# A recurrence with routing in its gaps: the first chunks' preparation reordered, routing slots moved next to their counts, logits in another PSUM bank, the last chunk's projection in pieces

**Trace summary.** The page is one execution under the profiler, slowest core; times in us unless marked ns, Lnnn a source line. Parts: engine busy times, 40 slices in busy tenths (PEclk is TensorE's granted clock), DMA queues, the critical chain, the costliest instruction groups (busy, mean ns, idle before and its releaser), DMA issues. The chain is left out here.

```text
span 841.3 us, 14414 instructions
## 1 busy us (share of the span) xinstructions
PE 667.2 (79%) x4659; PEld 521.9 (62%) x4659; DVE 484.8 (58%) x1294; ACT 292.3 (35%) x537; POOL 315.8 (38%) x370
## 2 busy tenths in 40 slices
PE   1887798988627999944659999997997985999970
PEld 1666576766515767733447887886885764677750
DVE  6583496878544644447345656765675554744433
ACT  1341335252001444434214435533542331444430
POOL 0103003033360577756102334332643555264345
PEclk9976898997565999975557979976986856999995
DMA  8799100023021353334566236415150621243329
GB/s 249 243 351 352 41 1 1 1 51 97 8 86 55 120 178 94 103 133 127 60 75 74 40 41 78 58 22 83 37 81 14 172 117 66 80 157 108 106 71 299
DMA packets 68188, 86.91 MB, mean 103 GB/s; under 512 B 8781, under 2 KB 62674, under 8 KB 67252
## 3 DMA queue, kind: packets, MB, share of 16 engines
q1 hardware_dynamic: 61300, 67.80, 34.2%
q0 software_dynamic: 6816, 18.19, 6.1%
HBM read 35.13 MB, written 39.06 MB: 88 GB/s over the span
## 5 line engine op out<-in xcount | busy, mean ns | idle before, releaser
L1217 POOL DMA_INDIRECT back<-f_yout,f_target x78 | 76.8, 985 | 108.3 <-ACT f_yout L1355 78.8
L1272 PE MATMUL bank<-f_wgu,f_xt 128*128 x312 | 111.1, 479 | 3.3 <-ACT f_xt L1340 3.3
L1890 POOL TENSOR_SCALAR_AFFINE_SELECT b_prob<-b_prob 128x512 f32<-128x512 f32 x60 | 38.3, 639 | 123.3 <-ACT b_prob L2123 123.1
L1101 POOL DMA_INDIRECT xs<-xn,f_slots x64 | 64.3, 1004 | 53.1 <-DVE f_cmp L980 19.7
L1417 DVE TENSOR_TENSOR f_hid<-f_act_g,bank 128x176 f32<-128x176 f32 x78 | 26.4, 338 | 96.3 <-ACT f_act_g L1347 92.8
L1294 PE MATMUL bank<-f_wd,f_hT 88*128 x312 | 80.9, 383 | 0.0
L2123 ACT ACTIVATE b_prob<-bank 128x1024 f32<-128x1024 f32 x60 | 61.4, 1024 | 53.7 <-PE bank L1964 53.5
L1272 PEld LDWEIGHTS bank<-f_wgu,f_xt 128*128 128x128 f32 x312 | 58.1, 196 | 30.3 <-issue 8.4
L2180 DVE COPY_PREDICATED bank<-b_later,bank 128x512 f32<-128x512 int32 x60 | 41.6, 693 | 38.2 <-PE bank L1935 30.6
L1294 PEld LDWEIGHTS bank<-f_wd,f_hT 88*128 88x128 f32 x312 | 53.7, 192 | 4.7
L1892 POOL TENSOR_SCALAR_AFFINE_SELECT b_prob<-b_prob 128x512 f32<-128x512 f32 x64 | 41.7, 652 | 33.9 <-ACT b_prob L2120 33.9
(11 more groups left out here) (303 smaller groups left out, 1595.5 us busy)
## 6 DMA issues: line engine op xcount, KB each, us to landing
xs<-xTf SPq DMA_DIRECT2D x8, 2176.0 KB, 19.1
f_xin<-xs SPq DMA_DIRECT2D x78, 136.0 KB, 2.1
f_wgu<-in_wgu SPq DMA_DIRECT2D x4, 1408.0 KB, 14.4
f_wgu<-back SPq DMA_DIRECT2D x8, 512.0 KB, 4.6
b_QS<-b_qh SPq DMA_DIRECT2D x32, 128.0 KB, 4.7
b_KS<-b_kh SPq DMA_DIRECT2D x32, 128.0 KB, 6.4
f_back<-back SPq DMA_DIRECT2D x8, 512.0 KB, 7.4
f_wd<-in_wd SPq DMA_DIRECT2D x4, 968.0 KB
```

Source lines behind the costliest of these rows:

```text
L1101: pool.indirect_dma_start(m.xs, bass.IndirectOffsetOnAxis(m.slots[:, g, c, i:i + 1], 0), xn[:, g * TPC + i], None)\
L1217: pool.indirect_dma_start(m.back, bass.IndirectOffsetOnAxis(target[:, g % AR:g % AR + 1], 0), yout[:, g % YB], None, bounds_check=2 * 2 * ...
L1272: mm = pe.matmul(psG[:, g % 2, 0:2 * FH], xt[:, g % 2, k * P:(k + 1) * P], m.gu[:, k, bass.ds(e, 2 * FH)], start=k == 0, stop=k == KD - 1)
L1890: pool.affine_select(halves_of[:, :, 0], halves_of[:, :, 0], [[0, 4], [-1, P]], ALU.is_gt, 0.0, base=0, channel_multiplier=1)
```

**Starting point.**

| | before |
|---|---|
| median of three runs | 839.12 us (838.83 to 843.97) |
| profiled execution, its own time / its span | 843.07 us / 841.3 us |
| busy share PE / DVE / ACT / POOL | 79% / 58% / 35% / 38% |
| 0 to 41 us: PE busy, granted clock | 19.7 us, 1.00 and 0.95 (two stretches) |
| 41 to 110 us: PE busy, granted clock | 55.6 us of 69, 0.77 |
| 110 to 165 us | 50.1 us of 55, 0.91 |
| 165 to 220 us | 41.6 us of 55, 0.78 |
| 220 to 250 us | 14.1 us of 30, 0.61 |
| experts of the second layer begin | about 258 us |

**Computes.**

```python
def layer_a(h, Wq, Wk, Wv, Wa, Wb, Wg, Wo, conv_q, conv_k, conv_v, rms_w):   # 6 heads of 64
    q, k, v = (causal_depthwise_conv(h @ W, c) for W, c in ((Wq, conv_q), (Wk, conv_k), (Wv, conv_v)))
    theta, psi = q[..., ::2] * inv_freq, k[..., ::2] * inv_freq
    phi = theta - previous(theta)
    alpha, beta = sigmoid(h @ Wa), sigmoid(h @ Wb)
    def step(state, inp):
        th, ps, ph, vt, at, bt = inp
        new = rotate(state, ph) * at[..., None] + bt[..., None] * rotate(vt, ps)
        return new, rotate(new, -th)
    _, out = scan(step, 0, (theta, psi, phi, v, alpha, beta))
    rms = rsqrt(mean(square(out), -1) + EPS)
    return (out * rms * rms_w * silu(h @ Wg)) @ Wo

def ffn(h):                                  # 8 experts, top 2, hidden 176
    probs = softmax(h @ router_w.T); vals, idx = top_k(probs, 2); combine = normalised(vals)
    return sum(combine[:, e] * (silu(gate_e(h)) * up_e(h)) @ down_e.T for e in range(8))

x = x + layer_a(layernorm(x), ...)
x = x + ffn(layernorm(x))
x = x + windowed_attention(layernorm(x), ...)
x = x + ffn(layernorm(x))
```

**Patch.** The weights and frequencies that are scaled first get a semaphore of their own and are loaded ahead of the two tap tables. GpSimd takes four of the eight tap products. ScalarE makes the angle rounding of chunk 0 before the second chunk's copy. Statistics, scaled rows and transposes of chunks 2 and 3 move ahead of the first chunk's convolution on VectorE, and the transposes of chunk 2 ahead of the betas on TensorE. The logits go to unused columns of `psB`, and the wait of the projection for `TAKEN` goes away. In the loop, VectorE works out slots, differences and payload right after the counts, between the two halves of `write`, instead of one iteration later; GpSimd sends six of the eight scatters of a chunk one iteration earlier. In the last chunk the inverse roots are made and spread in two pieces (four heads, two heads), the projection runs in three pieces, with the ranks after the first of them, and GpSimd makes the last statistics after four scatters instead of six.

```diff
...
         def tail_xn_dve(dve, tl, it):
             dve.wait_ge(tl.mv_ready, now(it + tl.turn0, TPC, TPC))
             dve.wait_ge(tl.rstd_ready, now(it + tl.turn0))
-            dve.wait_ge(tl.xT_ready, before(it + tl.turn0))
...
+        scale_in, angle_in, value_in, gate_in = sem("scale_in"), sem("angle_in"), sem("value_in"), sem("gate_in")
...
-        angle_loads = [(wk_raw, t["wk"].rearrange("(k p) m -> p k m", p=P)),
-                       (freq, t["freq"].broadcast_to([P, F])),
-                       (ck_raw, t["ck"].rearrange("(o j) m -> o j m", o=1).broadcast_to([P, TAPS, F])),
+        scale_loads = [(wk_raw, t["wk"].rearrange("(k p) m -> p k m", p=P)),
                        (wq_raw, t["wq"].rearrange("(k p) m -> p k m", p=P)),
+                       (freq, t["freq"].broadcast_to([P, F]))]
+        angle_loads = [(ck_raw, t["ck"].rearrange("(o j) m -> o j m", o=1).broadcast_to([P, TAPS, F])),
                        (cq_raw, t["cq"].rearrange("(o j) m -> o j m", o=1).broadcast_to([P, TAPS, F]))]
...
         SENT_AHEAD = 6
+        LAST_AHEAD = 4
+        LOGITS = slice(2 * NE * TPC, 3 * NE * TPC)
...
-                def rms_spread(it):
...
+                def rms_spread(it, u):
+                    pe.wait_ge(rms_ready, now(it, u + 1, NRMS))
+                    heads = (4, 5, 4, 5) if u else (0, 1, 2, 3)
                     for i in range(TPC):
-                        for u, heads in enumerate(((0, 1, 2, 3), (4, 5, 4, 5))):
...
                     last.then_inc(rb_ready, 1)
...
+                def project_out_by_head(it, g):
+                    pe.wait_ge(o2_ready, now(it, g // 2 + 1, NOUT))
+                    for i in range(TPC):
+                        last = pe.matmul(yT[:, i * D:(i + 1) * D], sq[:, g, i * P:(i + 1) * P], wof[:, g],
+                                         start=g == 0 and i % 2 == 0, stop=g == GT - 1, skip_group_check=True)
+                    if g == GT - 1:
+                        last.then_inc(tl.y_ready, 1)
...
+                first_transposed(2)
...
-                    pe_logits(pe, m, xTf, it, psY[:, 0])
+                    pe_logits(pe, m, xTf, it, psB[:, 0, LOGITS])
                 for it in range(NCH):
                     ahead = it + 1 < NCH
                     if ahead:
                         angles(it + 1, 0)
-                    if it == 0:
-                        first_transposed(2)
                     squares(it)
                     if ahead:
                         angles(it + 1, 1)
...
                         tail_pe(pe, tl, it - 1)
                     if ahead:
                         decays(it + 1)
-                        rms_spread(it)
+                    rms_spread(it, 0)
+                    if ahead:
+                        rms_spread(it, 1)
...
                     if it > 0:
                         routed_logits(it - 1)
-                    if not ahead:
-                        rms_spread(it)
-                    if it > 0:
-                        pe.wait_ge(m.route, routed(0, it - 1, TAKEN))
-                    project_out(it)
-                    if it > 0:
-                        pe_ranks(pe, m, 0, it - 1, psB[:, 0])
                     if ahead:
+                        project_out(it)
+                        if it > 0:
+                            pe_ranks(pe, m, 0, it - 1, psB[:, 0])
                         for i in range(VT, NVG):
                             value_or_gate(it + 1, i)
-                    if it > 0:
-                        pe.wait_ge(m.route, routed(0, it - 1, COPIED))
-                    if ahead:
+                        if it > 0:
+                            pe.wait_ge(m.route, routed(0, it - 1, COPIED))
                         betas(it + 1)
                         alphas(it + 1)
+                    else:
+                        rms_spread(it, 1)
+                        project_out_by_head(it, 0)
+                        pe_ranks(pe, m, 0, it - 1, psB[:, 0])
+                        project_out_by_head(it, 1)
+                        project_out_by_head(it, 2)
                 tail_pe(pe, tl, NCH - 1)
...
+                def angle_weights(u):
...
-                tail_act(act, t0, 1)
+
+                angle_weights(0)
...
                 act.activation(wvh[:], wv_raw, ACT.Copy).then_inc(wvh_done, 1)
+                angle_weights(1)
...
                 act.activation(wgh[:], wg_raw, ACT.Copy).then_inc(wgh_done, 1)
...
                 rounded(0)
+                tail_act(act, t0, 1)
                 sigmoids(0)
                 values_out(0)
                 turns(0)
+                tail_act(act, t0, 2)
                 gates(0)
                 for it in range(NCH):
                     squares(it)
-                    if it == 0:
-                        tail_act(act, t0, 2)
                     means(it)
                     if it + 1 < NCH:
                         rounded(it + 1)
...
-                    if it > 1:
-                        act_tanh(act, m, xn, 0, it - 2)
                     if it + 1 < NCH:
                         sigmoids(it + 1)
                         values_out(it + 1)
                         turns(it + 1)
                         gates(it + 1)
-                act_tanh(act, m, xn, 0, NCH - 2)
+                    if it > 0:
+                        act_tanh(act, m, xn, 0, it - 1)
...
-                tail_pool(pool, t0, 1)
...
+                pool.wait_ge(folded, 2)
+                pool.wait_ge(angle_in, 16 * len(angle_loads))
+                for dst, taps_of, src in ((kq, ck_raw, wk_raw), (qq, cq_raw, wq_raw)):
+                    for k in range(KD):
+                        pool.tensor_tensor(dst[:, k, :, P:2 * P], taps_of[:, :, P:2 * P],
+                                           src[:, k, P:2 * P].unsqueeze(1).broadcast_to([P, TAPS, P]), ALU.mult).then_inc(unit1_folded, 1)
+                for c in range(1, NCH):
+                    tail_pool(pool, t0, c)
...
-                    pool.tensor_tensor(rms[:], ms[:], minus_half[:, 0:TPC * HA], ALU.pow).then_inc(rms_ready, 1)
...
+                    for h0, h1 in ((0, 4), (4, HA)):
+                        by_h = lambda a: a[:, 0:TPC * HA].rearrange("p (t h) -> p t h", h=HA)[:, :, h0:h1]
+                        pool.tensor_tensor(by_h(rms), by_h(ms), by_h(minus_half), ALU.pow).then_inc(rms_ready, 1)
                 decays(0)
                 for it in range(NCH):
-                    if it == 0:
-                        tail_pool(pool, t0, 2)
-                        tail_pool(pool, t0, 3)
-                    else:
+                    if it > 0:
                         tail_pool(pool, tl, it - 1)
                     deviations(it)
                     if it + 1 < NCH:
                         decays(it + 1)
                     if it > 1:
-                        for i, c in SENDS:
+                        for i, c in SENDS[SENT_AHEAD:]:
                             pool_scatter(pool, m, xn, 0, it - 2, i, c)
-                for i, c in SENDS[:SENT_AHEAD]:
+                    if 0 < it < NCH - 1:
+                        for i, c in SENDS[:SENT_AHEAD]:
+                            pool_scatter(pool, m, xn, 0, it - 1, i, c)
+                for i, c in SENDS[:LAST_AHEAD]:
                     pool_scatter(pool, m, xn, 0, NCH - 2, i, c)
                 tail_pool(pool, tl, NCH - 1)
-                for i, c in SENDS[SENT_AHEAD:]:
+                for i, c in SENDS[LAST_AHEAD:]:
...
-                    dve.wait_ge(angle_in, 16 * len(angle_loads))
+                    dve.wait_ge(scale_in, 16 * len(scale_loads))
...
                 def fold(u):
                     cols = slice(u * P, (u + 1) * P)
-                    dve.wait_ge(folded, 2)
-                    for dst, taps_of, src in ((kq, ck_raw, wk_raw), (qq, cq_raw, wq_raw)):
-                        for k in range(KD):
-                            dve.tensor_tensor(dst[:, k, :, cols], taps_of[:, :, cols],
-                                              src[:, k, cols].unsqueeze(1).broadcast_to([P, TAPS, P]), ALU.mult).then_inc(folded, 1)
-                    dve.wait_ge(folded, 6 + 5 * u)
+                    if u == 0:
+                        dve.wait_ge(folded, 2)
+                        dve.wait_ge(angle_in, 16 * len(angle_loads))
+                        for dst, taps_of, src in ((kq, ck_raw, wk_raw), (qq, cq_raw, wq_raw)):
+                            for k in range(KD):
+                                dve.tensor_tensor(dst[:, k, :, cols], taps_of[:, :, cols],
+                                                  src[:, k, cols].unsqueeze(1).broadcast_to([P, TAPS, P]), ALU.mult).then_inc(folded, 1)
+                        dve.wait_ge(folded, 6)
+                    else:
+                        dve.wait_ge(unit1_folded, 2 * KD)
                     dve.tensor_tensor(kq[:, :, :, cols], kq[:, :, :, cols], qq[:, :, :, cols], ALU.subtract).then_inc(folded, 1)
...
+                def write_scaled(it):
...
```

(84 more changed lines are left out.)

**Outcome.** The edit saved 2.7% of the run time.

| | before | after |
|---|---|---|
| median | 838.97 us (10 runs, 836.55 to 843.97) | 818.86 us (10 runs, 812.0 to 832.71) |
| ratio to before | | 0.9731, 95% interval 0.9697 to 0.9765 |
| profiled execution, own time / span | 843.07 / 841.3 us | 816.37 / 814.6 us |
| first value matmul of chunk 0 | 39.53 us | 37.93 us |
| first value matmul of chunk 1 | 98.14 us | 74.43 us |

A forecast was written before the change was run, and what follows sets the result against it. The first layer, ending at about 258 us with TensorE as its spine, bounds the change; everything after moves unchanged. Start 21, middle 1 and end 11 us sum to about 33 of 839, giving 806 us, range 797 to 817.

The forecast's parts named there:

- the start: First layer's beginning: TensorE no longer waits for late preparation by other engines; 16 us of gaps plus 5 us of clock, 21 us.
- Waits for the late rows: Start: transposes of chunks 2 and 3 wait 5.4 and 5.0 us for rows made after the first scan; both waits go.
- Clock behind the waits: Start: matmuls after each of three gaps run at the lower clock (0.63 against 0.39 us each); without gaps, another 5 us.
- Earlier tap weights, 2 us: Start: VectorE idles 4.1 us until the last tap table; loading what it scales first ahead of the tables saves about 2 us.
- The wait of 3.6 us for the first angles: Start: TensorE waits 3.6 us because ScalarE stands behind the second chunk's transposes; that wait goes.
- Middle, 1 us gained: Loop: projection's logits wait (9.7 us over three chunks) goes, but ranks need the choice and betas the counts; 1 us gained.
- the forecast's case for a loss: Late GpSimd products cost 10 us, slots 4 us in each of two chunks, end gains two scatters; 845 us, chance 0.02 slower.
- End, 11 us: From projection's start to last transposes, 24 us: routing overlaps the projection in pieces, fewer scatters delay the deviation; 11 us gained.
- the scatters: End, on GpSimd: four scatters instead of six delay the last deviation; part of the end's 11 us, not sized alone.

**Why the prediction had the direction right and the gain too large.**

The main cause: statistics, scaled rows and transposes of the third and fourth input chunk (chunks 2 and 3) now run in VectorE's idle time ahead of the first scan, so that TensorE no longer stops for them, and the matmuls behind the stops run more at the upper level of the clock (granted 0.91 instead of 0.71 between the first values of chunks 0 and 1). With these tails alone put back, the kernel took 835.88 us instead of 818.86, and the experts' layer began 19.1 us later.

The forecast was 806 us, from 839 less 33, with a range of 797 to 817. It gave 21 us to the start (up to the first value matmuls of chunk 1), 1 to the middle (up to the transposes of chunk 2's normalised output, the fourth of the loop) and 11 to the end (up to the experts). The median is 818.86 us, just above the range; the ratio of 0.9731 to the kernel before makes it 816.5 us of 839.12, just inside. The traces put the experts' start 27.9 us earlier: 23.7 from the start, 3.3 lost in the middle, 7.4 gained at the end. These are single executions: traces with the same start code put the start at 20.3 to 23.7 us, and traces with the same end code put the end at 7.4 to 9.9; in those with the larger gain logits and projection ran faster (logits in 2.1 and 2.3 us instead of 3.6).

- **Waits for the late rows: right.** 10.4 us of waits in two places (5.4 and 5.0) went to none.
- **Clock behind the waits: right in kind, too small.** An estimate of 5 us stood for it. Between the first values of chunks 0 and 1 the same 202 matmuls took 33.4 instead of 45.2 us, 11.8 us less. With the late rows alone put back they took 40.9 us, so by these traces 7.5 of the 11.8 belong to them; the rest was not isolated, and six traces with the early rows spread from 32.3 to 36.0 us.
- **Earlier tap weights, 2 us: wrong.** The first angles start 2.2 us later, not earlier. GpSimd's four products of 512 columns take 1.7 us each, and while they run VectorE's take up to 1.76 us instead of 0.68, and its subtraction 2.17 instead of 1.22. With all products on VectorE they took 0.68 us each and the angles began at 18.29 instead of 21.84 us. The Trainium skill's page "SBUF — State Buffer", section "Who interferes with whom", says that a VectorE instruction with two SBUF inputs contends with a GpSimd instruction that reads SBUF. The trace agrees, with those 1.76 against 0.68 us. Little of the loss reached the first values: they started only 1.0 us earlier with the fast products, as VectorE's early tails stand ahead of the first angle's subtraction.
- **The wait of 3.6 us for the first angles: right for ScalarE, but most of the gain is not there.** ScalarE's rounding no longer stands behind other copies, and 0.4 us of the wait is left, in part because the angles themselves begin late: when they began at 18.29 us, the wait was 3.50 us again, now for VectorE, which had the early tails to do first. This wait and the tap weights together were forecast at 5.6 us; the first values of chunk 0 came 1.6 us earlier. That the start reached its 21 us all the same is luck: the clock behind the waits made up for what these two terms lacked.
- **Middle, 1 us gained: wrong in sign.** The sum counted that betas need the counts, now copied after half of the write, but not that the slots (3.8 us) stand ahead of the scan on VectorE; slots ahead of the scan, at 4 us in each of two chunks, stood only in the forecast's case for a loss. TensorE's 9.7 us of waits for the logits became 10.0 us for counts and choice. With slots and counts in their old places and all else changed, second to fourth transposes took 84.65 instead of 89.63 us.
- **End, 11 us: too large, and the mis-sized term is the scatters.** The forecast took the last transposes as the end. From the projection's start to them, its own measure, 24.2 us became 17.5. Against the fourth transposes they came 10.1 us earlier, but the experts only 7.4 us. The last scatter ends the layer: the matmuls behind the layer's barrier start 3.92 to 3.96 us after it ends, in eight traces, and eight scatters and one deviation follow the routing on GpSimd in either order. With six scatters ahead of the deviation instead of four, the last transposes came 2.5 us later against the ranks and the experts at the same 24.20 us behind them, so this part of the change gained nothing. What did move the end was the rank computation ahead of two thirds of the projection: with the projection whole again, the experts stood 5.0 us later behind the fourth transposes. The remaining 2.4 of the end's 7.4 us are as much as the wait of 2.3 us for the copied logits, which is gone, but were not isolated from the spread in two pieces.

The start brought 2.7 us more than forecast, the middle 4.3 and the end 3.6 less, which leaves 5.1 us of the shortfall against 33 in the traces. The rest, between 27.9 us there and some 22 by the ratio, lies in the two profiled executions, 4.1 us above the median before and 2.5 us below it after; in which stretch it arose was not shown.

**What to carry to other kernels.**

Where one engine's fixed order makes it stop for another's late preparation, move the preparation into that other engine's earlier idle time, and count the slow matmuls behind each stop as well as the stop: here they cost 7.5 us beside 11.9 us of idle time when the early tails alone were put back. Before putting routing steps "next to their data", ask which chain they now stand in front of: 3.8 us of small steps ahead of a scan, with the counts copied behind half of a write, made two iterations 5 us longer. For the end of a stage, follow every engine to the barrier; a transfer chain that starts from the same result may end later than the matmuls one looks at.

**What the hardware showed that was not expected.**

Work given to GpSimd slowed the engine that it should relieve: three of VectorE's four two-input products of 128x512 f32 went from 0.68 to 1.75 us or a little more while GpSimd's ran at 1.7 us, and all took 0.68 us again with GpSimd's products taken away. And what TensorE's clock took behind its stops was of the size of the stops: the same 202 matmuls cost 45.2 us in a stretch with 13.4 us of stops (granted clock 0.71), 40.9 us in one with 15.0 (0.76) and 33.4 us in one with 3.1 (0.91).
